# A gated mixture-of-experts layer: shared expert in blocks of 512 tokens, sorted rows unpadded

**Profiler page.** The page is one execution under the profiler, slowest core; times in us unless marked ns, Lnnn a source line. Parts: engine busy times, 40 slices in busy tenths (PEclk is TensorE's granted clock), DMA queues, the critical chain, the costliest instruction groups (busy, mean ns, idle before and its releaser), DMA issues.

```text
span 279.7 us, 5421 instructions
## 1 busy us (share of the span) xinstructions
PE 222.4 (80%) x1472; PEld 205.4 (73%) x1472; DVE 185.0 (66%) x575; ACT 140.1 (50%) x398; POOL 164.1 (59%) x174
## 2 busy tenths in 40 slices
PE   2355858899959698799699599999887969998560
PEld 2354757799958687798599499998776859997440
DVE  0764467987499999998777357673645535557670
ACT  3323658777762344147464466763535435656210
POOL 0378545678643442257777647777777777752361
PEclk9995599999989899799999779999999989999997
DMA  6262343436442202217653513233333434224961
GB/s 176 72 219 82 129 128 80 134 125 230 126 162 91 66 24 89 91 20 222 234 164 105 188 43 114 90 105 113 98 107 99 105 99 117 96 77 148 359 245 38
DMA packets 12651, 35.05 MB, mean 125 GB/s; under 512 B 2960, under 2 KB 5136, under 8 KB 12624
## 3 DMA queue, kind: packets, MB, share of 16 engines
q1 hardware_dynamic: 5040, 18.19, 19.7%
q0 software_dynamic: 5280, 14.42, 16.9%
q10 hardware_dynamic: 2304, 2.10, 2.2%
HBM read 25.39 MB, written 8.26 MB: 120 GB/s over the span
## 4 chain that ended last, share of the span: by engine, by line
PE 41%; DVE 23%; DMA 12%; issue 9%; POOL 7%; ACT 5%; DVEq 1%; ACTq 0%; SPq 0%
PE psG L636 6%; PE psG L638 6%; PE psG L637 6%; DMA y_d<-ysb,didx 5%; DMA stage<-units 4%; DVE hid L823 3%; DVE bm L866 3%; PE psY L666 2%; PE psH L647 2%; PE psX L597 2%; PE psG L755 2%; POOL xT L412 2%; PE psY L667 2%; PE psY L669 2%; PE psY L670 2%
## 5 line engine op out<-in xcount | busy, mean ns | idle before, releaser
L823 DVE TENSOR_TENSOR hid<-act,psG 128x176 f32<-128x176 f32 (+1 forms) x90 | 31.0, 345 | 58.9 <-ACT act L496 58.6
L402 POOL TENSOR_TENSOR W<-stage,W 128x256 fp32r<-128x256 f32 (+1 forms) x42 | 44.3, 1082 | 37.3 <-ACT W L483 37.3
L416 POOL DMA_INDIRECT y_d<-ysb,didx x47 | 45.9, 976 | 21.3 <-ACT ysb L521 11.9
L636 PE MATMUL psG<-W,xT 128*128 (+1 forms) x158 | 53.0, 336 | 2.6 <-DVE W L799 2.6
L496 ACT ACTIVATE act<-psG 128x176 f32<-128x176 f32 (+1 forms) x90 | 29.1, 323 | 48.2 <-PE psG L638 47.2
L638 PE MATMUL psG<-W,xT 128*128 (+1 forms) x158 | 52.8, 334 | 0.0
L637 PE MATMUL psG<-W,xT 128*128 (+1 forms) x158 | 52.6, 333 | 0.0
L504 ACT ACTIVATE hT<-psH 128x256 fp32r<-128x256 f32 x90 | 34.6, 384 | 8.4 <-PE psH L648 7.8
L647 PE MATMUL psH<-ca,hid 128*128 128x128 f32 x90 | 26.9, 298 | 12.8 <-DVE hid L823 12.6
L521 ACT ACTIVATE ysb<-psY 128x256 f32<-128x256 f32 x47 | 18.2, 386 | 31.0 <-DMA y_d<-ysb,didx 25.1
L636 PEld LDWEIGHTS psG<-W,xT 128*128 128x128 f32 x158 | 31.3, 198 | 2.8 <-issue 2.8
(11 more groups left out here) (156 smaller groups left out, 558.4 us busy)
## 6 DMA issues: line engine op xcount, KB each, us to landing
stage<-units SPq DMA_DIRECT2D x20, 608.0 KB, 3.9
fin<-y_d SPq DMA_DIRECT2D x8, 512.0 KB, 7.4
stage<-ctx_w SPq DMA_DIRECT2D x2, 512.0 KB, 5.9
xs<-xn ACTq DMA_DIRECT2D x8, 128.0 KB, 2.0
xn_d<-xn ACTq DMA_DIRECT2D x8, 128.0 KB, 2.5
y_d<-ysb,didx POOLq DMA_INDIRECT x47, 2.4
xg<-xn_d,gidx POOLq DMA_INDIRECT x23, 3.3
cb<-const_b SPq DMA_DIRECT2D x1, 367.0 KB, 3.4
```

What stands on the lines that cost most here:

```text
L402: ins = pool.tensor_tensor(dst, src, f32(hi), ALU.subtract)
L416: pool.indirect_dma_start(y_d, bass.IndirectOffsetOnAxis(ap=didx[:, j:j + 1], axis=0), ysb[:, j % 4, :], None).then_inc(s_scat[j % 4], 16)
L636: pe.matmul(o, xT[:, slot, 0, b], whi, start=(k == 0), stop=False)
L823: v.tensor_tensor(hid[:, u, 0:width], act[:, u, 0:width], psG[u][:, up:up + width], ALU.mult).then_inc(s_hid, 1)
```

**Old kernel.**

| what | us |
|---|---|
| median of three runs (range) | 282.88 (280.63 to 283.46) |
| the profiled execution: time, span | 281.56, 279.7 |
| busy in the span: TensorE, VectorE | 222.4, 185.0 |
| busy in the span: GpSimd, ScalarE | 164.1, 140.1 |
| last transpose of a hidden tile starts at | 255.93 |
| mean granted TensorE clock, as a share of full speed | 0.933 |

**Task.**

```python
x = x + tanh(g_xattn) * first_layer(layernorm(x))       # one of 4 experts, inner width 256
h = layernorm(x)                                        # 1024 x 256
probs = softmax(h @ router_w.T)                         # 16 experts
vals, idx = top_k(probs, 4)                             # weights not renormalized
moe = sum over e of w[:, e] * ((silu(h @ gate_w[e].T) * (h @ up_w[e].T)) @ down_w[e].T)   # inner width 176
shared = (silu(h @ shared_gate_w.T) * (h @ shared_up_w.T)) @ shared_down_w.T              # inner width 704
out = x + tanh(g_ffn) * (moe + sigmoid(h @ se_gate_w.T) * shared)
```

**Change tried.** The shared expert is turned round: its weights are stationary and the tokens move, 512 at a time, so that its hidden tile comes out transposed already and needs no transposes. It becomes 12 blocks (2 halves of the tokens, 5 blocks of 128 of the inner width and one of 64, whose gate and up go through one product): blocks 0 to 8 ahead of the sorted steps, 9 to 11 behind them. The rows sorted by expert aren't padded any more. They are gathered tile by tile (32 indirect gathers), stored in order, and each of 47 steps loads one tile of 128 from there; a tile that holds rows of several experts takes one step for each, and the rows of other experts are sent to a spare place by the scatter's destination, worked out on VectorE at every step. The loads and stores of sorted rows share SyncE's queue with the late weights. Scatters have eight buffers. There are 13 weight slots instead of 17, and the last five experts' weights are loaded and split between sorted steps. The routing's parts stand between the blocks.

```diff
 LO = 64
-CH = 4
-CA = CH - 1
 T1 = NT + E1 - 1
-T2 = (TOPK * TOK + E2 * (P - 1)) // P
-J1, J2 = T1 + 1, T2 + 1
-BEFORE = NT // 2
-N2 = T1 + CA * NT + BEFORE
-N3 = N2 + T2
-N = N3 + NT - BEFORE
+T2 = TOPK * NT + E2 - 1
+J1 = T1 + 1
+NS = TOPK * NT
+N = T1 + T2
 GB = T1 + NT
-YB = T1 + NT + BEFORE
-LATE = E2 - TOPK + 1
 G = 4
-EARLY = G + NT
-RING = 8
+RX = 8
+RY = 8
+RG = 8
+AHEAD = 14
 S1 = 6
...
+SLOTS = 13
+SB = 3
+HALF = NT // 2
+FB = 6
+FI = 704
+REST = FI - (FB - 1) * P
+BLOCKS = 2 * FB
+PRE = BLOCKS - FB // 2
+SHW = 6 * D // 2
+LASTW = 2 * D
...
-        W = sb("W", [P, E2 + 1, SLOT], F32R)
+        W = sb("W", [P, SLOTS, SLOT], F32R)
+        late_w = sb("late_w", [P, 4 * SHW + 2 * LASTW], F32R)
...
-        ysb = sb("ysb", [P, 4, D])
+        hb = sb("hb", [P, 2, 2, 2 * D], F32R)
+        ysb = sb("ysb", [P, RY, D])
...
+        LATE_AT = {T1 + j + m: (u, m) for j, u in ((1, 19), (4, 20), (11, 21), (20, 22), (29, 23)) for m in range(3)}
+        HI_AT.update({n: [part] for n, part in LATE_AT.items()})
+        LO_AT = {n + 2: part for n, part in LATE_AT.items()}
+        POOL_LO = [0] + list(range(2, 16))
+        POOL_AT = {3: 5, 5: 6, 6: 7, 9: 8}
...
+            sp.wait_ge(s_bu, FB - 1)
+            sorted_v = sorted_d.rearrange("(t p) d -> p t d", p=P)
+            later = {1: 19, 2: 20, 3: 21, 12: 22, 16: 23}
+            def store_sorted(t):
+                sp.wait_ge(s_gath[t % RG], 16 * (t // RG + 1))
+                sp.dma_start(sorted_d[t * P:(t + 1) * P, :], xn[:, t % RG, :]).then_inc(s_sorted[t % RG], 16)
+            for t in range(RG):
+                store_sorted(t)
+            sp.wait_ge(s_et, 1)
+            for j in range(T2):
+                if j in later:
+                    load_unit(later[j])
+                t = sp.value_load(tile2[0:1, 1, j:j + 1], min_val=0, max_val=NS - 1)
+                if j < NS:
+                    sp.wait_ge(s_sorted[j % RG], 16 * (j // RG + 1))
+                if j >= RX:
+                    sp.wait_ge(s_xt, GB + j - RX + 1)
+                sp.dma_start(rows_of(j), sorted_v[:, bass.ds(t, 1), :].rearrange("p o d -> p (o d)")).then_inc(s_row[j % RX], 16)
+                if j + RG < NS:
+                    store_sorted(j + RG)
+            sp.wait_ge(s_mm2, N)
+            for i in range(RY):
+                sp.wait_ge(s_scat[i], 16 * len(range(i, T2, RY)))
...
-            def gather_sorted(j):
-                if j >= EARLY + RING:
-                    pool.wait_ge(s_xt, GB + j - RING + 1)
-                elif j >= EARLY + G:
-                    pool.wait_ge(s_mm1, N2)
-                elif j >= EARLY:
-                    pool.wait_ge(s_xt, GB + j - EARLY + 1)
-                pool.indirect_dma_start(rows_of(j), None, xn_d, bass.IndirectOffsetOnAxis(ap=gidx2[:, j:j + 1], axis=0)).then_inc(rows_sem(j)[0], 16)
+            def sort_tile(t):
+                if t >= RG:
+                    pool.wait_ge(s_sorted[t % RG], 16 * (t // RG))
+                pool.indirect_dma_start(xn[:, t % RG, :], None, xn_d, bass.IndirectOffsetOnAxis(ap=gidx2[:, t:t + 1], axis=0)).then_inc(s_gath[t % RG], 16)
             def scatter(j):
+                pool.wait_ge(s_dest, j + 1)
                 pool.wait_ge(s_ysb, j + 1)
-                pool.indirect_dma_start(y_d, bass.IndirectOffsetOnAxis(ap=didx[:, j:j + 1], axis=0), ysb[:, j % 4, :], None).then_inc(s_scat[j % 4], 16)
+                pool.indirect_dma_start(y_d, bass.IndirectOffsetOnAxis(ap=didx[:, j:j + 1], axis=0), ysb[:, j % RY, :], None).then_inc(s_scat[j % RY], 16)
...
-            for n in range(T1 + INVERSE_AT + 2 * TOPK):
+            split_lo(4)
+            for n in range(T1 + 2):
                 if 0 <= n - E1 - 1 < NT:
                     rsqrt(1, n - E1 - 1)
-                for u in SPLIT_AT.get(n, []):
-                    if u in POOL_LO and n > 1:
-                        split_lo(u)
+                if n in POOL_AT:
+                    split_lo(POOL_AT[n])
+            for u in range(9, 16):
+                split_lo(u)
             pool.wait_ge(s_idx2, 1)
             pool.wait_ge(s_xnd, 16 * NT)
             pool.wait_ge(s_xt, GB)
-            for j in range(EARLY):
-                gather_sorted(j)
-            for j in range(T2 + 4):
-                if j < G:
-                    gather_sorted(EARLY + j)
-                    gather_sorted(EARLY + G + j)
-                if EARLY + RING <= j + RING < T2:
-                    gather_sorted(j + RING)
-                if j >= 4:
-                    scatter(j - 4)
+            for t in range(AHEAD):
+                sort_tile(t)
+            for j in range(T2):
+                scatter(j)
+                if j + AHEAD < NS:
+                    sort_tile(j + AHEAD)
...
+            def block_hi(i):
+                p, rows = (i + 1) % 2, P if i % FB < FB - 1 else REST
+                a.wait_ge(s_bhid, i + 1)
+                if i >= 2:
+                    a.wait_ge(s_bo, i - 1)
+                if i == 1:
+                    a.wait_ge(s_mm2, T1)
+                if i == PRE:
+                    a.wait_ge(s_mm2, N)
+                a.activation(hb[0:rows, p, 0, :], psG[p][0:rows, :], ACT.Copy).then_inc(s_bhi, 1)
...
+            def block_inner(i, o, first, done):
+                h, b = divmod(i, FB)
+                w, width = block_w(b)
+                for k in range(KD):
+                    c = first + k * P
+                    hi = xT[:, HALF * h:HALF * (h + 1), 0, k * P:(k + 1) * P]
+                    lo = xT[:, HALF * h:HALF * (h + 1), 1, k * P:(k + 1) * P]
+                    pe.matmul(o, w[:, c:c + P], hi, start=(k == 0), stop=False)
+                    pe.matmul(o, w[:, c:c + P], lo, start=False, stop=False)
+                    mm = pe.matmul(o, w[:, width + c:width + c + P], hi, start=False, stop=(k == KD - 1))
+                mm.then_inc(done, 1)
+            def block_gate(i):
+                p = (i + 1) % 2
+                if i < FB:
+                    wait_unit(pe, 2 + i)
+                if i < 2:
+                    pe.wait_ge(s_hid, T1 - 1 + i)
+                elif i == PRE:
+                    pe.wait_ge(s_hid, N)
+                else:
+                    pe.wait_ge(s_blo, i - 1)
+                if i % FB == 0:
+                    pe.wait_ge(s_xlo, T1 + HALF * (i // FB + 1))
+                block_inner(i, psG[p][:, :], 0, s_bg)
+            def block_up(i):
+                p = (i + 1) % 2
+                if i < 2:
+                    pe.wait_ge(s_htlo, T1 - 1 + i)
+                elif i == PRE:
+                    pe.wait_ge(s_htlo, N)
+                block_inner(i, psH[p][:, :], D, s_bu)
+            def block_outer(i):
+                p, b = (i + 1) % 2, i % FB
+                w, width = block_w(b)
+                start, stop = b == 0 or i == PRE, b == FB - 1 or i == PRE - 1
+                pe.wait_ge(s_blo, i + 1)
+                if i == 0:
+                    pe.wait_ge(s_yacc, T1)
+                elif i == FB:
+                    pe.wait_ge(s_yacc, T1 + HALF)
+                elif i == PRE:
+                    pe.wait_ge(s_ysb, T2)
+                for t in range(HALF):
+                    o, c = psYb[t // 2][:, (t % 2) * D:(t % 2 + 1) * D], slice(t * P, (t + 1) * P)
+                    first = start and t % 2 == 0
+                    whi, wlo = w[:, width - D:width], w[:, 2 * width - D:2 * width]
+                    pe.matmul(o, hb[:, p, 0, c], whi, start=first, stop=False, skip_group_check=True)
+                    if b < FB - 1:
+                        pe.matmul(o, hb[:, p, 1, c], whi, start=False, stop=False, skip_group_check=True)
+                    mm = pe.matmul(o, hb[:, p, 0, c], wlo, start=False, stop=stop, skip_group_check=True)
+                mm.then_inc(s_bo, 1)
...
+            x_transpose(T1 + 3)
+            block_gate(0)
+            transpose(T1 - 1)
+            outer(T1 - 2)
+            block_up(0)
+            x_transpose(T1 + 4)
+            outer(T1 - 1)
+            for t in range(HALF):
+                logits(t)
+            x_transpose(T1 + 5)
+            block_gate(1)
+            x_transpose(T1 + 6)
+            block_up(1)
+            x_transpose(T1 + 7)
+            block_outer(0)
+            for t in range(HALF, NT - 1):
+                logits(t)
+            block_gate(2)
+            logits(NT - 1)
+            block_up(2)
+            block_outer(1)
+            block_gate(3)
+            block_up(3)
+            block_outer(2)
+            pe.wait_ge(s_sel, 2)
+            ranks(E2, sel[:, :], NT * E2)
+            block_gate(4)
+            block_up(4)
+            block_outer(3)
+            order_rounds(0)
+            block_gate(5)
+            order_rounds(1, 2)
+            block_outer(4)
+            order_rounds(3, 4)
+            block_gate(6)
+            order_rounds(5)
+            block_outer(5)
+            block_up(6)
+            order_rounds(6, 7)
+            block_gate(7)
+            block_up(7)
```

(307 more changed lines are left out.)

348 lines of the change are left out of this document (163 added, 185 removed).

**Outcome.** The changed kernel takes 314.45 us (median of four runs, 311.0 to 316.79) against 281.75 us for the kernel before beside it: a ratio of 1.12, 95% interval 1.112 to 1.128. It is slower by about 33 us.

A forecast was written before the change was run, and what follows sets the result against it. Two stages: up to the first sorted step, paced by VectorE's routing chain and a weight wait (12 us gained), and the sorted steps (7 us gained); 2 us lost behind them. 17 us off 282.9 gives 266 us, range 254 to 283.

The forecast's parts named there:

- The sorted steps: 47 sorted steps: 2.2 us a step, 7 us gained, with 32 gathers instead of 47, 14 ahead, and eight buffers.
- strongest other way: Sorted rows' extra trip, in one queue with late weights, starves the steps: 2.57 us each, 290 us; chance of slower 0.13.
- the stage before: Sorted stage of the kernel before: averages 2.36 us a step, taking 7 us off for the four shared steps.
- The first sorted step: End of the first stage: first sorted step at 126 us instead of 137.66, 12 us gained.
- the gain of 16 us: VectorE's routing: about half its shared work leaves its queue, so the order is known at 109 us instead of 125.
- the trip of the rows: Before the first sorted step: eight gathers, a store and a load, about 17 us, covered only in part by the last blocks.
- The blocks' matmuls: Shared expert's blocks on TensorE: 0.23 us per 512-column matmul, 4.2 us a full block, 2.3 us a last one.
- the nine blocks: Shared expert's blocks ahead of the sorted steps: nine blocks are 36 us.
- The end: Behind the sorted steps: three blocks take about 13 us instead of 7, cover part of the result loads; 2 us lost.

**Why the prediction was wrong.**

**The main cause.** In the traces 46 us lie between forecast and measurement: 26 in the sorted steps, 18 ahead of them and 2 behind. The sorted rows go round a closed loop of in-order queues: scatter, gather and store have to come before the next load leaves SyncE's queue, because the load stands behind a store of a tile eight ahead, whose gather GpSimd starts only after an older scatter. One round took 10.5 us and covered three steps, so the steps that still had a gather to come took 3.7 us each (164.65 to 220.37 us for fifteen) where a step takes TensorE 2.0 at full clock. With only the stores brought from eight to three tiles ahead of the loads the kernel took 286.1 us instead of 314.5, and with only the gathers put ahead of all scatters 291.0 us. With one gather fewer ahead it took 347.4 us. The traffic was the same in all of them.

**The sorted steps: the step that failed.** The prediction took 2.2 us a step, 7 us gained in all, from fewer gathers, more of them ahead and eight result buffers. It summed how busy GpSimd, VectorE and TensorE would be. The first to the last step took 128.1 us, 2.8 us a step, 18.9 us more than before, and while the loop ran no engine was full (TensorE, the fullest, was busy for 52 of the 76 us from 144 to 220). With the stores three tiles ahead of the loads instead of eight, so that the loop covers eight steps and no longer binds, the same stage took 103.8 us, 2.26 us a step and 5.4 us less than before: the estimate of the work was right, and the order of the queues was not looked at. The prediction did name a starving in-order queue as its strongest other way, but priced it at GpSimd's 2.57 us a pair; a loop costs its latency over its distance, 10.5 us over three. (Two of its sums are slightly off and change nothing: the stage before comes to 2.37 us a step by its terms, not 2.36, and that other way to 292 us, not 290.)

**The first sorted step: wrong by 18 us.** It was put at 126 us, with the sorted order known at 109 us; measured are 144.2 and 123.95, against 137.7 and 125.9 before. So 15 of the 18 us lie ahead of the known order, 3 behind it. The step that failed there is the gain of 16 us that taking half of the shared expert's work off VectorE was to bring to the order; 2 came of it. Two lines of VectorE's timeline (the first the top values, before; the second the same, after) show what the order started from:

```profile
77.33 0.75 DVE L933 MAX8 best<-psR 128x8 f32<-128x16 f32 x8
```

```profile
85.07 0.75 DVE L1173 MAX8 best<-psR 128x8 f32<-128x16 f32 x8 [3.77 <-PE psR L860]
```

From the top values to the order VectorE did get faster, 38.9 us against 48.6, as was argued. But the top values came 7.7 us later, and this took most of it back. For 3.8 us of that VectorE stood idle, waiting for the last tile's logits, which stand behind parts of three blocks in TensorE's order; the rest was not taken apart. Behind the order the trip of the rows (gather, store, load) was put at 17 us that the last blocks cover in part. In the trace with the stores close ahead of the loads the first tile was transposed 11 us after the order was known, and the first step was no earlier: TensorE waited 5.5 us for the last block ahead of the sorted steps, whose SiLU ScalarE had put behind a split of weights that needs the routing's memory free. The lateness of the first step is the largest part of the 6 us by which that kernel is still slower than before (6.7 us, plus 4.3 at the end, less 5.4 gained in the sorted steps). Moving that split was not tried.

**The blocks' matmuls: right, and of little use.** The three matmuls of 512 columns of one half-product start 0.23 us apart, as predicted (87.81 to 88.51 us for three). But the nine blocks that were to take 36 us of TensorE stretch from 64.7 to 143.1 us, because VectorE's routing sets the pace there, as it did before: from the top values to the order VectorE was busy for 33.3 of the 38.9 us.

**The end: the blocks right, their cover too large.** Three blocks behind the sorted steps, put at 13 us, took 12.3 (276.55 to 288.8). But the stretch from the last sorted step's start to the end came out 4.1 us longer where 2 were predicted, so less was hidden behind the blocks than was counted on; why, was not looked into.

**The clock added to it.** The granted clock was 0.82 from 144 to 176 us and 1.00 from 226 to 274. In the first stretch the matmuls of 352 columns of the steps at 149.09, 164.65 and 175.14 us, which follow waits of 2.6 to 3.4 us for rows, start 0.29 us apart instead of 0.16, at the lower of the two levels (1.2 GHz, not 2.4). The waits came first there and the loop makes them; what share of a round the clock takes was not measured.

**What to carry to other kernels.**

When data goes through several in-order queues, write down for each load what stands ahead of it in its queue and follow that back until the same kind of load appears again: the latency of the round over the number of steps between is a floor for the step, whatever the busy shares say, and a lookahead constant changes only the number of steps (here a round took 11.0 us over two steps and 10.5 over three; with two, three and four steps to a round the kernel took 347.4, 314.5 and 302.1 us). Keep a store that waits for something far ahead out of the front of a load that is needed soon; more lead is not safer (eight tiles of lead cost 28 us against three). Where the trace names as the end of a wait an operation that had no reason to be late, move that operation alone before believing it.

The Trainium skill, Perfetto Trace Analysis, section DMA Optimizations, says that it may make sense, above all where there are loops or control flow, to start inputs from one engine and outputs from another. The queue's rows agree that sharing one is costly here (nothing started for 9.7 us at 150.79); a second queue was not tried, and reordering the one was enough for 28 us.

**What the runs showed of the hardware that was not expected.**

The same VectorE operation of the routing (128 x 512, both inputs in SBUF) took 0.69 us or up to 2.18 us. The slow ones fall on GpSimd's splits of weights. VectorE's timeline and GpSimd's, in the changed kernel:

```profile
100.84 2.18 DVE L1106 TENSOR_TENSOR bm<-cb,posj 128x512 fp32r<-128x512 f32 x1
...
108.31 0.69 DVE L1106 TENSOR_TENSOR bm<-cb,posj 128x512 fp32r<-128x512 f32 x1
...
110.04 2.18 DVE L1106 TENSOR_TENSOR bm<-cb,posj 128x512 fp32r<-128x512 f32 x1
```

```profile
100.67 7.18 POOL L427 TENSOR_TENSOR W<-stage,W 128x704 fp32r<-128x704 f32 x6 [5.67 <-ACT W L506]
109.87 3.62 POOL L427 TENSOR_TENSOR W<-stage,W 128x704 fp32r<-128x704 f32 x3 [2.02 <-ACT W L506]
```

The operation at 108.31 us, with GpSimd idle, is the fast one. Of the eight of its kind in the changed kernel the three beside an idle GpSimd took 0.68 to 0.69 us, the five beside a split 1.21 to 2.18. The Trainium skill, SBUF — State Buffer, section Who interferes with whom, says that a VectorE instruction with two SBUF inputs contends with a GpSimd instruction that reads SBUF; the rows agree, with up to 1.5 us for one operation. The kernel before shows the same 2.18 us once, so this doesn't explain the slowdown, but it lengthens the way to the order: if each of the 24 operations that build the one-hots (this one and two of 128 x 128, or 128 x 192 before) had taken its fastest time, they would have been shorter by some 10 us in the changed kernel and 5 in the one before, an estimate from these rows. So VectorE's gain on the routing was partly lost to GpSimd's splits; moving them was not tried.
